# A fused cross-attention, self-attention and quantized linear layer: projections moved behind the attention, query weights loaded along it, weight rows turned on TensorE

### What is the reference?

```python
def _L0_xattn_ref(query, key):
    a = jnp.einsum('bqd,bkd->bqk', query, key)
    e = jax.nn.softmax(a, axis=-1)
    return jnp.einsum('bqk,bkd->bqd', e, key)
...
    q = jnp.einsum('bsD,Ddh->bsdh', x, Wq) + bq          # Wq: 2048 x 64 x 32
    k = (jnp.einsum('bsD,Ddh->bsdh', x, Wk) + bk)[..., 0]
    v = (jnp.einsum('bsD,Ddh->bsdh', x, Wv) + bv)[..., 0]
    scores = jnp.einsum('bsdh,bse->bsde', q, k) * scale
    p = jax.nn.softmax(scores, axis=-1)
    o = jnp.einsum('bsde,bse->bsd', p, v)
    out = jnp.broadcast_to(o[..., None], o.shape + (n_heads,))
...
    w = weight_q3.astype(jnp.float32) / 7.0 * (x_max - x_min) + x_min
    w = w.reshape(OUT, IN)
    out = jnp.einsum('bsi,oi->bso', x, w) + bias.astype(jnp.float32)
...
    x = x + _L0_xattn_ref(_layernorm(x, axis=-1), ctx_4096)   # x (64, 32, 2048), ctx (64, 257, 2048), f32
    x = x + _L0_attn_ref(_layernorm(x, axis=-1), L0_attn_Wq, ...)
    x = x + _L0_ffn_ref(_layernorm(x, axis=-1), ...)          # OUT = IN = 2048
```

### What was edited?

All sixteen projections now stand behind the attention (before: six inside it). The query weights are loaded one block per attention tile for tiles 1 to 9 and two for tiles 10 to 13, through three buffers that are idle during the attention, in place of all at once after tile 0; the small weights and biases are loaded with tile 2. All sixteen blocks of weight rows are turned by TensorE, the last four between the first four products; the DMA transposes of rows are gone. Self-attention units leave the attention stage: eleven run beside the projections, seven beside the first products, and the other 46 in the twelve tiles after. The eight products beside use two pairs of banks for the first six.

```diff
-SELF_PERIODS = {t: (2 * (t - 2), 2 * (t - 2) + 1) for t in range(2, 14)}
-SELF_CUTS = tuple(24 + 10 * (n // 3) + 3 * (n % 3) for n in range(13))
+W_AT = {t: (t - 1,) if t < 10 else (2 * t - 11, 2 * t - 10) for t in range(1, 14)}
+UNIT_AT = {**{n: n for n in range(2 * NS)}, 13: 8, 14: 9, 15: 10}
+UNITS_BEFORE = 18
+SELF_CUTS = tuple(min(UNITS_BEFORE + 4 * n, NS * NT - 3 * (12 - n)) for n in range(13))
 SELF_TILES = {i: tuple(range(SELF_CUTS[i - 2], SELF_CUTS[i - 1])) for i in range(2, 14)}
-BY_PE = 3 * TPB
-ROW_HOME = (0, 1, 0, 2, 3, 1, 0, 2, 3, 1, 0, 2, 0, 2, 0, 2)
+ROWS_AT = {0: 0, 1: 1, 2: 2, 4: 3, 5: 4, 7: 5, 8: 6, 9: 7, 11: 8, 12: 9, 13: 10, 14: 11}
+SCALED_AT = {2: 3, 3: 4, 6: 5, 7: 6, 8: 7, 9: 8, 10: 9, 12: 10, 13: 11, 14: 12, 15: 13}
+ROW_HOME = (1, 0, 2, 1, 0, 0, 2, 0, 1, 0, 2, 0, 2, 0, 2, 3)
 W_HOME = (0, 1, 3, 2)
-EARLY = tuple(range(6))
-LATER = tuple(t for t in range(NT) if t not in EARLY)
-ORDER = EARLY + LATER
-POS = {t: n for n, t in enumerate(ORDER)}
-BESIDE = ((0, 0), (0, 1), (0, 2), (1, 0), (1, 1), (1, 2), (0, 3), (1, 3))
+BESIDE = ((0, 0), (0, 1), (0, 2), (1, 0), (1, 1), (0, 3), (1, 2), (1, 3))
...
-        w_stage = [arena[:, 4 * SLOT + n * D:4 * SLOT + (n + 1) * D] for n in range(4)]
+        w_stage = [prod[:], turned[:, D:2 * D], qkv[:].rearrange("p t n -> p (t n)")[:, 0:D]]
...
-            sp.dma_start(w_proj[:, :, DH:2 * DH], Wk.rearrange("(c p) d o -> p c (d o)", p=P)
-                         ).then_inc(small_loaded, 16)
-            sp.dma_start(w_proj[:, :, 2 * DH:3 * DH], Wv.rearrange("(c p) d o -> p c (d o)", p=P)
-                         ).then_inc(small_loaded, 16)
-            sp.dma_start(bias_qkv[:, DH:2 * DH], bk.rearrange("d o -> o d").broadcast_to((P, DH))
-                         ).then_inc(small_loaded, 16)
-            sp.dma_start(bias_qkv[:, 2 * DH:3 * DH], bv.rearrange("d o -> o d").broadcast_to((P, DH))
-                         ).then_inc(small_loaded, 16)
-            for c in range(W_CHUNKS):
-                load_w(c)
-            sp.wait_ge(w_summed, W_CHUNKS)
...
-                        sp.wait_ge(stats2_ready, t)
+                    sp.wait_ge(stats2_ready, t)
                     load_x(t + 2)
-                if t == 1:
+                for c in W_AT.get(t, ()):
+                    load_w(c)
+                if t == 2:
                     sp.dma_start(rng_of, ranges).then_inc(rng_loaded, 16)
...
             def turn_xn2(t):
-                if t in LATER[2:]:
-                    pe.wait_ge(later_ready, LATER.index(t) - 1)
+                if t < 2:
+                    pe.wait_ge(xn2_ready, t + 1)
                 else:
-                    pe.wait_ge(xn2_ready, POS[t] + 1)
+                    pe.wait_ge(later_ready, t - 1)
...
             def project(t):
                 pe.wait_ge(bank_copied, EMPTIED[TURN["xn2", t, 3]])
-                if t == EARLY[0]:
+                if t == 0:
                     pe.wait_ge(w_summed, W_CHUNKS)
                     pe.wait_ge(small_loaded, 64)
-                if t in EARLY:
-                    pe.wait_ge(x1_ready, 4 * t + 4)
-                    source, target = xn2T, qkv_sums[0]
+                    pe.wait_ge(last_prob_ready, NT)
+                elif t == 1:
+                    pe.wait_ge(x1_ready, 4 * NT)
                 else:
-                    n = LATER.index(t)
-                    if n >= 2:
-                        pe.wait_ge(qkv_read, POS[t] - 1)
-                    elif n == 0:
-                        pe.wait_ge(last_prob_ready, NT)
-                    else:
-                        pe.wait_ge(x1_ready, 4 * NT)
-                    source, target = later_T[n % 2], qkv_sums[(n + 1) % 2]
+                    pe.wait_ge(qkv_read, t - 1)
+                source, target = later_T[t % 2], qkv_sums[(t + 1) % 2]
...
-                    if j == XN2_GROUP and t - 1 in EARLY:
-                        turn_xn2(t - 1)
                     if j + 1 < GROUPS:
                         turn_group(t, j + 1)
-                    if j == PROJECT_GROUP and t - 1 in EARLY:
-                        project(t - 1)
                     score_group(t, j)
                 if t + 1 < NT:
                     turn_xn1(t + 1)
                 else:
-                    turn_xn2(LATER[0])
-                    turn_xn2(LATER[1])
+                    turn_xn2(0)
+                    turn_xn2(1)
                 turn_probs(t)
                 if t == 0:
                     weigh_keys(t)
...
                 if t > 0:
                     weigh_keys(t)
 
-            for n, t in enumerate(LATER):
-                project(t)
+            for n in range(NT):
+                project(n)
                 if n == 0:
                     pe.wait_ge(x1_ready, 4 * NT)
-                turn_rows(n)
-                if n + 2 < len(LATER):
-                    turn_xn2(LATER[n + 2])
-            for n in range(len(LATER), BY_PE):
-                turn_rows(n)
+                if n in ROWS_AT:
+                    turn_rows(ROWS_AT[n])
+                if n + 2 < NT:
+                    turn_xn2(n + 2)
             pe.wait_ge(qkv_read, NT)
             for k, (p, d) in enumerate(BESIDE):
                 wait_block(d)
                 wait_tokens_turned(pe, p)
                 product(p, d, k)
+                if k < TPB:
+                    turn_rows(OT - TPB + k)
...
             factors1(0)
             for t in range(NT):
-                own = SELF_PERIODS.get(t, ())
                 if t >= 1:
                     factors2(t - 1)
-                for u in own:
-                    product(u)
                 if t + 1 < NT:
                     factors1(t + 1)
-                for u in own:
-                    weigh(u)
-            add_self(0)
-            factors3(0)
-            add_least(0)
-            factors2(NT - 1)
-            add_least(1)
+            for t in range(3):
+                add_least(t)
             pool.wait_ge(bias_loaded, 16)
-            add_bias(0)
-            add_least(2)
-            add_least(3)
-            add_self(1)
-            for t in range(4, OT):
-                add_least(t)
-                if t == 7:
+            for n in range(NT):
+                if n - 1 in UNIT_AT:
+                    weigh(UNIT_AT[n - 1])
+                if n in UNIT_AT:
+                    product(UNIT_AT[n])
+                if n == 3:
+                    factors2(NT - 1)
+                elif n == 4:
+                    add_self(0)
+                elif n == 5:
+                    factors3(0)
+                elif n == 7:
+                    add_bias(0)
+                elif n == 8:
+                    add_self(1)
+                elif n == 9:
                     factors3(1)
-                elif t == 12:
+                elif n == 11:
                     add_bias(1)
+                if n in SCALED_AT:
+                    add_least(SCALED_AT[n])
+            weigh(10)
...
```

More of the change, by code:

```diff
@@ L84, in turn_order @@
     for t in range(NT):
-        for j in range(GROUPS):
-            if j == XN2_GROUP and t - 1 in EARLY:
-                tokens("xn2", t - 1)
-            if j + 1 < GROUPS:
-                group(t, j + 1)
+        for j in range(1, GROUPS):
+            group(t, j)
         if t + 1 < NT:
@@ L98, in turn_order @@
             group(t + 1, 0)
-    for n in range(len(LATER)):
-        tokens("rows", n)
-        if n + 2 < len(LATER):
-            tokens("xn2", LATER[n + 2])
-    for n in range(len(LATER), BY_PE):
+    for n in range(NT):
+        if n in ROWS_AT:
+            tokens("rows", ROWS_AT[n])
+        if n + 2 < NT:
+            tokens("xn2", n + 2)
+    for n in range(OT - TPB, OT):
         tokens("rows", n)
@@ L111 @@
 WIDE = NBANK + 3
+BESIDE_BANKS = (1, 2, 5, 6)
 EMPTIED, BANK_OF, BEFORE = [], [], []
@@ L119, in is_wide, with banks_for @@
     return (kind == "keys" and name[2] >= 2 * GC) or (kind == "xn1" and t >= 1) or kind in ("xn2", "rows")
+def banks_for(name):
+    if name[0] == "rows" and name[1] >= OT - TPB:
+        return BESIDE_BANKS
+    return range(WIDE if is_wide(name) else NBANK)
 def place_turns():
-    latest = {n: None for n in range(WIDE)}
-    since = {n: n - WIDE for n in range(WIDE)}
+    latest = {n: None for n in range(WIDE + 1)}
+    since = {n: n - WIDE for n in range(WIDE + 1)}
     for n, name in enumerate(TURNS):
@@ L127, in place_turns @@
         EMPTIED.append(sum(1 for other in TURNS[:n + 1] if (other[0] in SPLIT) == split))
-        home = min(range(WIDE if is_wide(name) else NBANK), key=lambda k: since[k])
+        home = min(banks_for(name), key=lambda k: since[k])
         BANK_OF.append(home)
@@ L236, in build @@
         qkv_sums = [pv[0][:, 0:NW], sums[:, 0:NW]]
-        bank = [psum(f"bank{n}") for n in range(NBANK)] + pv[1:4]
+        bank = [psum(f"bank{n}") for n in range(NBANK)] + pv[1:4] + pv[0:1]
         y_high = [pv[(k + 1) % 4] for k in range(4)]
@@ L245, in build @@
         keys_loaded = [sem(f"keys_loaded{n}") for n in range(SLOTS)]
```

(211 more changed lines are left out.)

235 lines of the change are left out of this document (92 added, 143 removed).

### What did one profiled run look like?

One profiled execution on the slowest core, in us unless ns is written; L12 is line 12 of the kernel. 1 busy time (PEld: TensorE's weight loads), 2 busy tenths in 40 slices (PEclk: granted clock), 3 DMA queues, 4 the chain that ended last, 5 costly groups with the idle time before them and its releaser, 6 DMA issues.

```text
span 1444.2 us, 23059 instructions
## 1 busy us (share of the span) xinstructions
PE 1344.6 (93%) x9648; PEld 799.4 (55%) x9648; DVE 719.6 (50%) x893; ACT 526.3 (36%) x941; POOL 707.1 (49%) x539
## 2 busy tenths in 40 slices
PE   6339999999998999999998999999999999999998
PEld 5126777766665666666994434444444444444443
DVE  1851355454545454529676535555545546645411
ACT  5024655655665666655652112111111111111100
POOL 1000344443453545206544438878768777876600
PEclk9759999999999999999999999999999999999999
DMA  9887777776887888867933652322212222222120
GB/s 323 356 339 279 267 293 277 260 257 242 301 287 294 306 303 303 307 257 283 318 117 88 176 152 59 80 88 88 88 59 88 61 57 88 88 88 80 38 59 29
DMA packets 175480, 271.57 MB, mean 188 GB/s; under 512 B 95761, under 2 KB 95761, under 8 KB 161681
## 3 DMA queue, kind: packets, MB, share of 16 engines
q1 hardware_dynamic: 174224, 261.71, 52.1%
q10 hardware_dynamic: 1152, 8.39, 1.5%
HBM read 215.55 MB, written 33.55 MB: 172 GB/s over the span
## 4 chain that ended last, share of the span: by engine, by line
PE 75%; SPq 10%; DMA 8%; DVE 4%; ACT 2%; issue 1%; POOL 0%; DVEq 0%; ACTq 0%; POOLq 0%
PE pv L647 15%; PE pv L649 15%; PE bank L648 12%; PE bank L527 9%; SPq L356 7%; PE pv L622 6%; DMA klast<-ctx 4%; PE sums L648 4%; PE pv L527 4%; PE pv L599 4%; PE sums L577 3%; PE sums L599 2%; DVE wqkv L913 1%; PE pv L618 1%; DMA arena<-x_scratch 1%
## 5 line engine op out<-in xcount | busy, mean ns | idle before, releaser
L647 PE MATMUL pv<-arena,turned 128*128 128x512 f16 x1024 | 389.1, 380 | 4.1 <-issue 3.5
L649 PE MATMUL pv<-arena,turned 128*128 128x512 f16 x1024 | 388.9, 380 | 0.0
L648 PE MATMUL bank<-arena,turned 128*128 128x512 f16 x768 | 291.7, 380 | 0.0
L1201 POOL TENSOR_TENSOR prod<-prod,qkv 128x1024 f32<-128x1024 f32 x64 | 158.3, 2473 | 204.9 <-DVE den L976 204.9
L711 ACT COPY arena<-bank 128x512 f32<-128x512 f32 x382 | 198.3, 631 | 147.4 <-PE bank L527 146.8
L527 PE MATMUL bank<-ident,arena 128*128 128x128 f32 x1528 | 194.6, 282 | 45.2 <-DMA arena<-ctx 45.1
L527 PEld LDWEIGHTS bank<-ident,arena 128*128 128x128 f32 x1528 | 169.4, 143 | 70.4 <-DMA arena<-ctx 45.3
L740 ACT ACTIVATE prod<-prod 128x1024 f32<-128x1024 f32 x64 | 69.9, 1091 | 362.2 <-POOL prod L1194 362.2
L976 DVE TENSOR_REDUCE den<-prod 128x16 f32<-128x1024 f32 x64 | 77.4, 1209 | 194.4 <-ACT prod L740 193.8
L647 PEld LDWEIGHTS pv<-arena,turned 128*128 128x128 f16 x1024 | 100.4, 98 | 126.1 <-issue 6.0
L649 PEld LDWEIGHTS pv<-arena,turned 128*128 128x128 f16 x1024 | 100.4, 98 | 121.5 <-issue 1.3
(11 more groups left out here) (109 smaller groups left out, 1607.3 us busy)
## 6 DMA issues: line engine op xcount, KB each, us to landing
arena<-ctx SPq DMA_DIRECT2D x256, 512.0 KB, 10.9
x_buf<-x SPq DMA_DIRECT2D x16, 1024.0 KB, 4.8
arena<-L_attn_Wq SPq DMA_DIRECT2D x16, 1024.0 KB, 7.5
x_scratch<-x_buf SPq DMA_DIRECT2D x16, 1024.0 KB, 12.6
x_buf<-x_scratch SPq DMA_DIRECT2D x16, 1024.0 KB, 4.7
out<-x_buf SPq DMA_DIRECT2D x16, 1024.0 KB, 3.8
arena<-x_scratch ACTq DMA_DIRECT2D x8, 1024.0 KB, 6.7
x_buf<-L_ffn_weight_q SPq DMA_DIRECT2D x6, 1024.0 KB, 4.9
```

Of the source, the lines that this page charges most:

```text
L647: nc.tensor.matmul(high, x_high[p][:, c, :], w_high[d][:, c, :], start=(c == 0), stop=False)
L648: nc.tensor.matmul(low, x_high[p][:, c, :], w_low[d][:, c, :], start=(c == 0), stop=(c == DC - 1))
L649: mm = nc.tensor.matmul(high, x_low[p][:, c, :], w_high[d][:, c, :], start=False, stop=(c == DC - 1))
L1201: nc.gpsimd.tensor_tensor(S, S, qkv[:, ORDER[m], 2 * DH:3 * DH].unsqueeze(1).broadcast_to((P, DS, DH)), ALU.mult).then_inc(weighted_ready, 1)
```

### How long did it take before?

| what | value |
|---|---|
| time, median of 3 (lowest to highest) | 1446.28 us (1445.6 to 1452.53) |
| the profiled execution: time, span, mean granted clock | 1445.92 us, 1444.2 us, 0.977 |
| busy: TensorE, its weight loads, VectorE, ScalarE, GpSimd | 1344.6, 799.4, 719.6, 526.3, 707.1 us |
| chain that ended last, by engine | TensorE 75%, SyncE's queue 10%, DMA 8%, VectorE 4%, ScalarE 2% |
| one projection matmul (128x192, f32), 16 to a tile | 326 ns |
| second GpSimd step of a unit (L1194) | 1943 ns |
| GpSimd adding the least value to a block of rows (L1208) | 4121 ns |
| turning 12 blocks of 128x128 f32 (L527) in the chain of waits | 1.31 us |
| attention stage | 0 to about 668 us |
| first of the 64 products of the last stage starts | about 767 us |
| idle of TensorE in 760 to 780 and in 820 to 840 us | 5.6 and 3.5 us |

### Did it help?

Change in run time: +3.3%.

The kernel after takes 1495.66 us (median of 4, 1493.26 to 1498.65) against 1446.77 us on the same chip: ratio 1.0331, 95% interval 1.0296 to 1.0365. It is 3.3% slower. The profiled execution took 1496.92 us, its span is 1495.2 us and the mean granted clock of TensorE in it 0.968.

The account below looks back on a forecast made before the run. It took attention tiles with a projection as bound by TensorE, and added 760 us to the first products and 678 us behind: 1438 us by cautious terms, 1428 us likeliest, 8 times in 10 between 1400 and 1448 us.

Parts of the forecast that it names:

- 10 us more for no row: Whole kernel: the cautious terms sum to 1438 us; the start or steps being a little better makes 1428 us likeliest.
- The attention stage: Start to end of attention: ends near 668 - 60 - 32 + 15 = 591 us.
- 60 us less at the start: Attention start: with query-weight loads spread out, tile 1 is weighed near 85 us, giving back about 60 us.
- six projections taken out: Attention tiles: moving six projections out shortens the attention by about 6 x 5.3 = 32 us.
- weight loads beside the keys: Attention tiles 1 to 13: 17 MB are 47 us of DMA; queue gaps hide most, 15 us left.
- The projection stage: Behind the attention: sixteen steps of 9.8 us, 157 us, plus 12 us; products start near 760 us.
- 12 us to get going: Start of the projection steps behind the attention: 12 us beside 157 us for sixteen steps.
- The products: First product to end: 677 us before, four row blocks add 8, gone idle times take 9, GpSimd a few: 678 us.
- The other side: Whole kernel: GpSimd paces sixteen steps at 12 us, weight loads hold tiles in full: 1505 us; slower by over 0.5%: 0.07.

### Why was the prediction wrong?

**What was forecast.** 1428 us, faster than the 1446 us before; measured are 1495.7 us. The terms summed to 1438 us, and I took off 10 us more for no row. Of the three stages the forecast had 591, 169 and 678 us; they took 596.2, 194.2 and 704.8 us.

**The main cause of the outcome.** Before the change 24 of the 64 self-attention units ran on GpSimd during the attention, where TensorE set the pace and GpSimd had room. There GpSimd held nothing up: it has 0% of the chain of waits of the kernel before. With every projection behind the attention no unit can start there, yet the first products need the self-attention of their token tiles. So units stand in the stage where TensorE turns weight rows and tokens, which themselves pass through VectorE, ScalarE and GpSimd. With sixteen of these units left out and all else as changed, the kernel took 1435.8 us and not 1495.7 us: 60 us, more than the 49 us that the change lost. The projection stage took 34.5 us less (194.2 to 159.7 us) and the time behind the first product 28.8 us less (704.8 to 676.0 us); the attention stage of that profiled execution was 6.4 us longer, for no known cause.

**The attention stage, right.** I had it end near 591 us and not 668 us, by 60 us less at the start, 32 us for six projections taken out and 15 us for weight loads beside the keys. It ends at 596.2 us. Tile 1 is weighed 56.2 us earlier (138.10 to 81.91 us), and the fourteen periods after it take 36.2 us and not 37.4 us on average, another 15.7 us, where 32 - 15 = 17 us were forecast. With the query weights loaded at once again the kernel took 1540.8 us, so spreading them is worth 45 us. In that run tile 1 is weighed 55 us later and the tiles behind it take 11.5 us less in all, which is what the spread loads cost them (15 us forecast). The mechanism was right.

**The projection stage, the step that failed.** I wrote that a step (one projection with its rows and tokens) takes 8.74 us, that GpSimd's unit of 6.3 us and row block of 4.1 us stretch it, and took 9.8 us a step and 12 us to get going, 169 us in all. It took 194.2 us. I had costed GpSimd by its busy time. (The 4.1 us were a mean that mixes in longer ones; in this stage a row block takes 3.64 us.) But GpSimd is busy only 128.5 of the 194.2 us: a unit goes from GpSimd to ScalarE, to VectorE, back to GpSimd and again to VectorE, and each of these engines runs it in program order between pieces of rows and tokens that themselves wait for TensorE. The lines of the timeline that show it once, at 640 to 660 us of the kernel after (start, length, engine, line, operation; in brackets the idle time before it):

```profile
650.69 3.69 POOL L1160 TENSOR_TENSOR x_buf<-x_buf,probs 128x2048 f32<-128x2048 f32 x1
654.35 2.34 POOL L1153 TENSOR_TENSOR prod<-prod,qkv 128x1024 f32<-128x1024 f32 x1
656.72 1.22 DVE L937 TENSOR_REDUCE num<-prod 128x16 f32<-128x1024 f32 x1 [5.83 <-POOL prod L1153]
658.57 1.28 DVE L970 SCALAR_TENSOR_TENSOR arena<-arena,bank 128x512 f16<-128x512 f16 x2
659.90 1.97 PE L510 MATMUL bank<-ident,arena 128*128 128x128 f32 x8 [11.34 <-DVE arena L970]
```

GpSimd adds the least value (L1160), then weighs a unit (L1153); VectorE waits 5.83 us to sum it (L937); only then does it split the rows (L970) that free TensorE's banks; TensorE has been idle for 11.34 us. Moving the split ahead of the sums gave 1490.5 us, and moving the row work ahead of the units on three engines gave 1503.8 us, with 11.65 us of idle TensorE at the same place, so this one order is not the cause. That it is the round trip in any order is argued from these two runs and their traces and not shown for all orders. With GpSimd's and ScalarE's pieces of the sixteen units cut to a sixteenth of their elements the kernel took 1456.4 us: about two thirds of the cost go with the length of these pieces.

**The products, the second term that was too small.** I wrote 678 us from the first product to the end, with "a few" us for later GpSimd work. It took 704.8 us. TensorE waits 20.6 us between the first products (0.95 + 8.64 + 6.34 + 4.66), where units 11 to 17 run; 4.1 us of waits stood there before. The four blocks of rows that TensorE now turns there, 7 us of work, are nearly paid for by waits that went: without the units this part takes 676.0 us, against 674.9 us before. From 885 us on TensorE has no wait, so the four units a tile behind it cost nothing.

**The clock adds to the waits.** In the projection stage the mean granted clock is 0.89 (0.96 before), and behind the first product 0.88 (0.97). After the idle 11.34 us above, eight turned blocks took 1.97 us at a granted clock of 0.50 (659.90 to 661.80 us), which is the lower level, 1.2 GHz; at 632.70 us, after a wait of 2.00 us, eight took 1.09 us at 1.00, which is 2.4 GHz. So the work behind the long waits is longer too. The forecast had no term for this. An estimate from the busy times: TensorE is busy 147.3 us in the projection stage for 129 us of work (91.8 us for 87 us before), and behind the first product 678.4 us (665.6 us before, and 7 us of work added), so of the 74 us of new loss about 19 us are work at the lower clock and 55 us are idle time. Without the sixteen units the two means are 0.95 and 1.00.

**The other side.** The strongest way to a slower kernel that I named was GpSimd pacing every step at 12 us, with weight loads that hold up every tile in full: 1505 us, and I gave "slower" 0.07. Its sum comes near the measured 1495.7 us partly by luck. Its projection stage was 12 + 192 = 204 us against 194.2 us; but the measured steps last between 7 and 21 us, with GpSimd idle for a third of the stage, which is no steady pace. The weight loads cost 11.5 us and not 47 us, and the time behind the first product, at 678 us, was 27 us too short there too.

**What stays open.** Without the units the projection stage still takes 159.7 us for 129 us of TensorE work. The trace names the splitting of token tiles 0 and 1 and a token load of 12.2 us, but no run took them away. Nor is it known how the last third of the units' cost divides between VectorE's sums and the passing of a unit from engine to engine. And no run put units back into the attention stage. As the change is built none can go there: the last two blocks of query weights are loaded with tile 13, and no projection can run before all are summed. Whether an earlier end of the spread loads would let some projections and units stay in the attention, and at what price, was not tried.

### What carries over to other kernels?

Before moving work out of a stage, ask which other engine's work depended on its being there: projections that are cheap on TensorE can be what lets a long GpSimd chain start early. The busy share of the busiest engine does not give the cost of a chain across engines in a stage with other chains: here GpSimd was busy for 128.5 of 194.2 us and the units still cost 60 us. Follow the round trip in the program orders of all engines. And ask what a good part of a change brings with it: the spread weight loads were worth 45 us here, but they complete the weights only with tile 13, so they themselves keep every projection, and with it every unit, out of the attention.

### What did the hardware show that I had not expected?

VectorE's scaling of a block of rows takes 2.29 us in most cases, before and after, but some take longer: one of sixteen in the kernel before (5.94 us) and five in the kernel after, up to 6.06 us. The timelines of VectorE and GpSimd at one such place:

```profile
699.65 4.07 POOL L1172 TENSOR_TENSOR x_buf<-x_buf,klast 128x2048 f32<-128x2048 f32 x1
...
699.81 6.06 DVE L960 SCALAR_TENSOR_TENSOR xn<-xn,probs 128x2048 f32<-128x2048 int32 x1
```

GpSimd began 0.16 us earlier and ended at 703.72 us; VectorE ended at 705.87 us, 2.15 us later, which is nearly the whole 2.29 us of a scaling by itself. So the numbers fit that it did not slow down but stood still until GpSimd's instruction was over. The Trainium skill, page "SBUF — State Buffer", section "Who interferes with whom", says that a VectorE instruction with two inputs in SBUF and a GpSimd instruction that reads SBUF exclude one another; by this rule, the trace agrees, 703.72 + 2.29 = 706.0 us against 705.87 us. In the other direction GpSimd's first factor step, 0.23 us at 675.80 us, took 2.14 us at 646.57 us, beside a scaling on VectorE that ran from 644.62 to 648.63 us. The instruction at 699.65 us adds a bias row and is no part of a unit. But three scalings behind the attention took 4.01 us beside a unit's step (at 644.62, 682.35 and 797.04 us); with the sixteen units left out every scaling behind the attention took at most 2.31 us. So units moved beside rows lengthen the row work itself. Over 2.29 us the four long scalings behind the attention have 8.9 us together; how much of the 60 us comes from this was not measured apart, but it is not the main part: with the row work ahead of the units on three engines every scaling behind the attention took at most 2.31 us, and that kernel took 1503.8 us.
